# Token shift by products on TensorE in place of DMA, in the two local layers of an eight-core kernel

### Which function is being tuned?

```python
def shift_token(t):
    t1, t2 = jnp.split(t, 2, axis=-1)
    t2 = jnp.pad(t2, ((0, 0), (1, 0), (0, 0)))[:, :-1]
    return jnp.concatenate([t1, t2], axis=-1)

def _layer(x, wqkv, qs, ksc, wo, lg, lb, w1, b1, w2, b2):
    ...
    h = shift_token(x)
    qkv = h @ wqkv
    q, k, v = jnp.split(qkv, 3, axis=-1)
    ...
    q = l2norm(q) * qs
    k = l2norm(k) * ksc
    q, k = rotary_xpos(q, k)
    o = local_attention(q, k, v)
    ...
    x = x + o @ wo
    h = shift_token(x)
    mu = h.mean(-1, keepdims=True)
    var = h.var(-1, keepdims=True)
    h = (h - mu) / jnp.sqrt(var + 1e-05) * lg + lb
    h = h @ w1 + b1
    a, g = jnp.split(h, 2, axis=-1)
    h = a * jax.nn.gelu(g, approximate=False)
    x = x + h @ w2 + b2
    return x
```

### Which lines change?

The shifted half is made by TensorE in PSUM bank 0, columns 64 to 128: a product of a matrix with ones above its diagonal (`moved[:, 0]`) with the tile's second feature half, and, for tiles that aren't the first of their sequence, a product that brings the last row of the tile before to row 0 (`moved[:, 1]`). The two matrices, 128 KB, are a new constant loaded at the start. VectorE takes the statistics in two halves of 64 features, the first from x and the second from PSUM, and one aggregation of both; it normalizes in two halves as well. The step `shift` is first in TensorE's round; `spread` and `n` move ahead in VectorE's round, and `power` ahead in GpSimd's. The three DMAs, their buffers and semaphores are gone. The attention scores, which use bank 0 too, wait for the normalizing (`f_n`), and the second residual sum waits for the shift of the tile after it. Three waits for the constants, not shown, count one load more.

```diff
@@ -106,6 +106,7 @@
 
 
         ident = sb("ident", [P, P])
+        moved = sb("moved", [P, 2, P])
         identb = sb("identb", [P, P], BF16)
         local_mask = sb("local_mask", [P, 2, H1 // 2, SPAN], BF16)
         causal_mask = sb("causal_mask", [P, SHARERS * P], BF16)
@@ -629,6 +630,7 @@
             sync.dma_start(mine[:, :], T["c_mine"]).then_inc(ld_const, 16)
             sync.dma_start(rope_own[:, :, :, :], T["c_rope_own"]).then_inc(ld_const, 16)
             sync.dma_start(lower[:, :, :], T["c_lower"]).then_inc(ld_const, 16)
+            sync.dma_start(moved[:, :, :], T["c_moved"]).then_inc(ld_const, 16)
             for g in range(1, NP):
                 for j in (1, 0):
                     strips(sp, sync.dma_start, g, j)
@@ -659,7 +661,7 @@
         sq = [rb(f"b_sq{i}", [P, INNER]) for i in range(2)]
         t1 = [rb(f"b_t1{i}", [P, INNER]) for i in range(2)]
         t2 = [rb(f"b_t2{i}", [P, INNER]) for i in range(2)]
-        RS, RV, RR, RH = 4, 5, 3, 3
+        RS, RV, RR = 4, 5, 3
         ss = [rb(f"b_ss{i}", [P, 2 * H1]) for i in range(RS)]
         rr = [rb(f"b_r{i}", [P, 2, INNER]) for i in range(RR)]
         qT = [rb(f"b_qT{i}", [P, H1 // 2, P]) for i in range(2)]
@@ -673,9 +675,8 @@
         rdl = [rb(f"b_rd{i}", [P, H1]) for i in range(2)]
         ooT = [rb(f"b_oT{i}", [P, INNER // P, P]) for i in range(2)]
         last_rows = ooT[1]
-        hS = [rb(f"f_h{i}", [P, D]) for i in range(RH)]
-        zrow = rb("f_zero", [1, D // 2])
         nn = [rb(f"f_n{i}", [P, D]) for i in range(2)]
+        parts6 = [rb(f"f_six{i}", [P, 2, 6]) for i in range(2)]
         nT = [rb(f"f_nT{i}", [P, P]) for i in range(2)]
         gl = [rb(f"f_g{i}", [HCH, 3, P]) for i in range(2)]
         uT = [rb(f"f_u{i}", [HCH, 3, P]) for i in range(2)]
@@ -694,23 +695,21 @@
             return min(n, N)
 
 
-        PE_STEPS = (("x", 0), ("v", 1), ("kT", 2), ("q", 0), ("p0", 4), ("k", 0), ("p1", 4), ("down", 6),
+        PE_STEPS = (("shift", 5), ("x", 0), ("v", 1), ("kT", 2), ("q", 0), ("p0", 4), ("k", 0), ("p1", 4), ("down", 6),
                     ("scores", 2), ("n", 5), ("values", 4), ("qT", 1), ("up0", 5), ("out", 4), ("up1", 5))
         ACT_STEPS = (("x", 0), ("v", 1), ("kT", 2), ("q", 0), ("exp0", 3), ("k", 0), ("exp1", 3), ("out", 4),
                      ("qT", 1), ("gelu", 5))
-        DVE_STEPS = (("kk", 1), ("spread", 5), ("p0", 4), ("clip", 1), ("qq", 0), ("second", 6), ("n", 5), ("p1", 4),
+        DVE_STEPS = (("spread", 5), ("kk", 1), ("n", 5), ("p0", 4), ("clip", 1), ("qq", 0), ("second", 6), ("p1", 4),
                      ("y_spread", 6), ("q", 0), ("nT", 5), ("k", 0), ("sums", 3), ("masked", 2), ("first", 4),
                      ("maxima", 2), ("gated", 5), ("y", 6))
-        POOL_STEPS = (("k", 1), ("power", 5), ("keep", 4), ("norms", 1), ("kn", 1), ("y", 6), ("p0", 3), ("q", 0),
+        POOL_STEPS = (("power", 5), ("k", 1), ("keep", 4), ("norms", 1), ("kn", 1), ("y", 6), ("p0", 3), ("q", 0),
                       ("p1", 3))
 
 
-        va_in, va_sum, h_in, h_sum = [], [0] * RV, [], [0] * RH
+        va_in, va_sum = [], [0] * RV
         for n in range(N):
             va_sum[n % RV] += 16 * (2 if TILES[n][2] else 1)
             va_in.append(va_sum[n % RV])
-            h_sum[n % RH] += 16 * 2
-            h_in.append(h_sum[n % RH])
 
 
         b_xT, b_h, b_q, b_k, b_v = sem("b_xT"), sem("b_h"), sem("b_q"), sem("b_k"), sem("b_v")
@@ -724,8 +723,7 @@
                                                    sem("b_keep"), sem("b_zero"))
         b_masked, b_ssk = sem("b_masked"), sem("b_ssk")
         ld_va = [sem(f"ld_va{i}") for i in range(RV)]
-        ld_h = [sem(f"ld_h{i}") for i in range(RH)]
-        ld_edge = [sem(f"ld_edge{i}") for i in range(RH)]
+        b_sh = sem("b_sh")
         f_eps, f_rstd = sem("f_eps"), sem("f_rstd")
         f_n, f_nTT, f_nT, f_g, f_a = sem("f_n"), sem("f_nTT"), sem("f_nT"), sem("f_g"), sem("f_a")
         f_gelu, f_u, f_w2, f_res = sem("f_gelu"), sem("f_u"), sem("f_w2"), sem("f_res")
@@ -747,6 +745,18 @@
                 pe.wait_ge(b_res, max(n - 4, 0))
                 tr(bank[7][:, XT], x[:, t, :], ident[:, :]).then_inc(b_xT, 1)
 
+            def shift_rows(n):
+
+                b, l, j, t = tile(n)
+                half = D // 2
+                pe.wait_ge(b_masked, last(n + 3))
+                pe.wait_ge(ld_const, 16 * 7)
+                if j:
+                    mm(bank[0][:, half:D], moved[:, 1, :], x[:, t - 1, half:], start=True, stop=False)
+                pe.wait_ge(b_res, n + 1)
+                done = mm(bank[0][:, half:D], moved[:, 0, :], x[:, t, half:], start=not j, stop=True)
+                done.then_inc(b_sh, 1)
+
             def project_v(n):
 
                 b, l, j, t = tile(n)
@@ -797,6 +807,7 @@
                 pe.wait_ge(b_qTc, n + 1)
                 pe.wait_ge(b_kTc, n + 1)
                 pe.wait_ge(b_masked, n)
+                pe.wait_ge(f_n, max(n - 2, 0))
                 pe.wait_ge(a_dve, A_OVER + 1)
                 for p in range(H1 // 2):
                     for hp in range(2):
@@ -880,7 +891,7 @@
                         done = mm(bank[1][:, a * P:(a + 1) * P], last_rows[:, a, :], wout0, start=True, stop=True)
                     done.then_inc(a_later, 1)
 
-            STEP = {"x": turn_x, "q": project_q, "k": project_k, "v": project_v, "qT": turn_q, "kT": turn_k,
+            STEP = {"shift": shift_rows, "x": turn_x, "q": project_q, "k": project_k, "v": project_v, "qT": turn_q, "kT": turn_k,
                     "scores": scores, "p0": lambda n: turn_p(n, 0), "p1": lambda n: turn_p(n, 1), "values": values,
                     "out": out_proj, "n": turn_n, "up0": lambda n: up_proj(n, 0), "up1": lambda n: up_proj(n, 1),
                     "down": down_proj}
@@ -1082,7 +1093,8 @@
 
                 dv.wait_ge(f_rstd, n + 1)
                 dv.wait_ge(f_nTT, max(n - 1, 0))
-                normal(nn[n % 2][:, :], hS[n % RH][:, :], stat[n % 4]).then_inc(f_n, 1)
+                normal(nn[n % 2][:, 0:D // 2], x[:, tile(n)[3], 0:D // 2], stat[n % 4])
+                normal(nn[n % 2][:, D // 2:], bank[0][:, D // 2:D], stat[n % 4]).then_inc(f_n, 1)
 
             def y_spread(n):
 
@@ -1111,18 +1123,19 @@
 
                 t = tile(n)[3]
                 dv.wait_ge(f_w2, n + 1)
-                if n < N - 1:
-                    dv.wait_ge(ld_edge[n % RH], 16 * (n // RH + 1))
+                dv.wait_ge(b_sh, last(n + 2))
                 vec.tensor_tensor(x[:, t, :], bank[7][:, 3 * P:], x[:, t, :], ALU.add).then_inc(f_res, 1)
 
             def row_statistics(n):
 
-                dv.wait_ge(ld_h[n % RH], h_in[n])
-                if n:
-                    dv.wait_ge(ld_edge[(n - 1) % RH], 16 * ((n - 1) // RH + 1))
-                else:
-                    dv.wait_ge(b_zero, 2)
-                spread(hS[n % RH][:, :], stat[n % 4], f_eps)
+                dv.wait_ge(b_sh, n + 1)
+                st, two = stat[n % 4], parts6[n % 2]
+                vec.bn_stats(two[:, 0, :], x[:, tile(n)[3], 0:D // 2])
+                vec.bn_stats(two[:, 1, :], bank[0][:, D // 2:D]).then_inc(v_own, dv.up())
+                dv.wait_ge(v_own, dv.steps)
+                vec.bn_aggr(st[:, 6:8], two[:, :, :]).then_inc(v_own, dv.up())
+                dv.wait_ge(v_own, dv.steps)
+                vec.tensor_scalar(st[:, 9:10], st[:, 7:8], EPS, None, ALU.add).then_inc(f_eps, 1)
 
             def last_half(r, step):
                 if (r, step) == (1, "k"):
@@ -1152,8 +1165,6 @@
 
             gp.wait_ge(a_oT, len(UNITS))
             gps.memset(hTa[0][:, 0:1], 0.0).then_inc(b_zero, 1)
-            gps.memset(zrow[:, :], 0.0)
-            gps.memset(hS[0][0:1, D // 2:], 0.0)
             for i in range(2):
                 done = gps.memset(kT[i][:, :, 0:WIN], 0.0)
             done.then_inc(b_zero, 1)
@@ -1240,18 +1251,6 @@
                     sync.dma_start(va[i][P - BLK:, :, :], vv[i][0:BLK, :, :]).then_inc(ld_va[i], 16)
                     if j < TPB - 1:
                         sync.dma_start(va[i1][0:WIN, :, :], vv[i][P - WIN:, :, :]).then_inc(ld_va[i1], 16)
-                n = r - 4
-                if 0 <= n < N:
-                    b, l, j, t = tile(n)
-                    i, i1 = n % RH, (n + 1) % RH
-
-                    sp.wait_ge(b_res, n + 1)
-                    sp.wait_ge(f_n, max(n - RH + 2, 0))
-                    sync.dma_start(hS[i][:, 0:half], x[:, t, 0:half]).then_inc(ld_h[i], 16)
-                    sync.dma_start(hS[i][1:P, half:], x[0:P - 1, t, half:]).then_inc(ld_h[i], 16)
-                    if n < N - 1:
-                        sync.dma_start(hS[i1][0:1, half:], x[P - 1:P, t, half:] if j < TPB - 1 else zrow[:, :]).then_inc(
-                            ld_edge[n % RH], 16)
                 after(r)
 
 
@@ -1821,6 +1820,9 @@
     bf16 = mybir.dt.np(BF16)
     f = np.float32
     c = {"c_ident": np.eye(P, dtype=f), "c_identb": np.eye(P).astype(bf16)}
```

(5 more changed lines are left out.)

### What did one profiled run look like?

One profiled execution on the slowest core, in us unless ns is written; L12 is line 12 of the kernel. 1 busy time (PEld: TensorE's weight loads), 2 busy tenths in 40 slices (PEclk: granted clock), 3 DMA queues, 4 the chain that ended last, 5 costly groups with the idle time before them and its releaser, 6 DMA issues.

```text
span 503.4 us, 10859 instructions; the slowest of 8 cores (498.7 to 503.4 us)
## 1 busy us (share of the span) xinstructions
PE 445.1 (88%) x4036; PEld 276.0 (55%) x4036; DVE 390.1 (77%) x773; ACT 368.2 (73%) x833; POOL 195.9 (39%) x227
## 2 busy tenths in 40 slices
PE   5899999999999899997678899998989787879995
PEld 2253444444444344443346666666767676657995
DVE  3888888888887888507998999899998886686442
ACT  3468887788887587774397999999998797346451
POOL 8400000002110411006898888788886653220000
PEclk9989999999999899999899999999998898997999
DMA  5122224430000000001101110242444000000000
GB/s 137 25 50 50 50 50 132 128 144 31 1 2 1 0 2 1 2 1 42 43 22 29 26 30 19 52 122 80 140 111 110 19 8 8 10 1 1 1 7 5
DMA packets 23715, 21.29 MB, mean 42 GB/s; under 512 B 10020, under 2 KB 18896, under 8 KB 23280
## 3 DMA queue, kind: packets, MB, share of 16 engines
q1 hardware_dynamic: 23232, 20.42, 15.7%
q10 hardware_dynamic: 432, 0.20, 0.2%
HBM read 12.74 MB, written 0.13 MB: 26 GB/s over the span
## 4 chain that ended last, share of the span: by engine, by line
PE 46%; DVE 27%; DMA 12%; issue 7%; POOL 3%; ACT 2%; SPq 2%; POOLq 0%
PE psum L315 12%; DMA f_h<-x 11%; PE psum L285 11%; DVE a_mx L506 8%; PE psum L384 3%; PE psum L298 3%; DVE b_t L997 3%; DVE b_p L1054 2%; DVE b_pT L1045 2%; PE psum L1518 2%; PE psum L856 2%; DVE b_t L999 2%; SPq L1250 2%; DVE b_t L998 2%; PE psum L1529 1%
## 5 line engine op out<-in xcount | busy, mean ns | idle before, releaser
L506 DVE TENSOR_REDUCE a_mx<-psum 128x1 f32<-128x1024 f32 x128 | 154.8, 1223 | 29.6 <-PE psum L315 29.6
L416 ACT ACTIVATE a_p<-psum 128x512 f32<-128x512 f32 x256 | 139.3, 599 | 39.3 <-PE psum L298 29.5
L315 PE MATMUL psum<-a_k,a_q 64*128 64x512 f32 x256 | 94.0, 454 | 3.0 <-DVE a_mx L506 3.0
L298 PE MATMUL psum<-a_shifted,a_k 64*128 64x512 f32 x256 | 93.7, 445 | 0.2 <-ACT a_shifted L444 0.2
L285 PE MATMUL psum<-a_p,a_v 128*9 128x256 f32 x1024 | 79.5, 385 | 0.2 <-ACT a_oT L452 0.2
L315 PEld LDWEIGHTS psum<-a_k,a_q 64*128 64x128 f32 x256 | 38.8, 187 | 58.8 <-DVE a_mx L506 35.9
L556 POOL CAST a_nmax<-a_mx 128x8 fp32r<-128x8 f32 x16 | 3.2, 197 | 154.8 <-DVE a_mx L506 154.8
L924 ACT ACTIVATE b_p<-b_p,b_mx,b_ss 128x128 f32<-128x128 f32 x128 | 61.4, 482 | 1.1 <-DVE b_mx L1067 0.9
L1192 POOL TENSOR_TENSOR b_ss<-b_ss,minus_half 128x16 f32<-128x16 f32 x16 | 46.6, 2910 | 2.3 <-DVE b_ss L1014 1.5
L1180 POOL TENSOR_TENSOR b_r<-b_t 128x512 f32<-128x512 f32 x32 | 40.6, 1272 | 4.3 <-DVE b_t L999 4.3
L298 PEld LDWEIGHTS psum<-a_shifted,a_k 64*128 64x128 f32 x256 | 38.0, 185 | 6.3 <-ACT a_p L416 4.1
(11 more groups left out here) (215 smaller groups left out, 925.8 us busy)
## 6 DMA issues: line engine op xcount, KB each, us to landing
b_va<-b_v SPq DMA_DIRECT2D x30, 128.0 KB, 2.4
b_rot<-in_c_rot SPq DMA_DIRECT2D x2, 1024.0 KB, 8.7
b_kT<-in_fc_w SPq DMA_DIRECT2D x8, 256.0 KB, 3.4
b_wqkv<-in_wqkv SPq DMA_DIRECT2D x2, 768.0 KB
b_rot<-in_c_rope SPq DMA_DIRECT2D x1, 1024.0 KB, 6.4
a_k<-a_hi SPq DMA_DIRECT2D x28, 32.0 KB
a_q<-a_hi SPq DMA_DIRECT2D x28, 32.0 KB
b_wqkv<-in_proj_w SPq DMA_DIRECT2D x3, 256.0 KB, 3.4
```

The source lines that it names most:

```text
L298: mm(out, krows[g][rows, kt * P:(kt + 1) * P], shifted[u % 2][rows, :], start=True, stop=True).then_inc(a_soon, 1)
L315: done = mm(out[i], qrows[g][rows, q0:q0 + P], krows[g][rows, i * BANK:(i + 1) * BANK], start=True, stop=True)
L416: act.activation(probs[t % PROBS][:, :], out, ACTF.Exp, scale=1.0 / float(DH0) ** 0.5).then_inc(a_act, 1)
L506: vec.reduce_max(mx[u % 2][:, qt, hh:hh + 1], psum[:, 2 * (k % 2):2 * (k % 2) + 2, :].rearrange("p a k -> p (a k)"), AXX).then_inc(a_dve, 1)
```

### What were the times without the change?

| what | value |
|---|---|
| median of 3 runs | 509.33 us (509.23 to 509.44) |
| the profiled execution, its own time | 505.17 us |
| the profiled execution, span of the slowest core | 503.4 us (cores 498.7 to 503.4) |
| busy over the span: TensorE (PE), VectorE (DVE), ScalarE (ACT), GpSimd (POOL) | 88%, 77%, 73%, 39% |
| busy in 272 to 352 us: PE, DVE, ACT, POOL | 71.88, 75.01, 75.89, 65.21 of 80 us |
| busy in 403 to 442 us: PE, DVE, ACT, POOL | 30.77, 28.23, 26.72, 14.86 of 39 us |
| chain that ended last, by engine | PE 46%, DVE 27%, DMA 12%, issue 7%, POOL 3%, ACT 2%, SPq 2% |
| of it, DMA f_h<-x | 11% |
| that DMA's starts on the chain in two rounds that follow each other | 300.42 and 311.77 us, 11.35 us apart |
| statistics of the first and the last tile start at | 270.1 and 440.6 us |

### Did it help?

Run time went up by 1.1%.

The kernel with the change takes 515.4 us (513.09 to 516.51), against 509.23 us before (507.59 to 509.44); the ratio is 1.0111, with a 95% interval of 1.0082 to 1.014. It is slower by about 6 us. The profiled execution took 513.09 us, its slowest core's span is 511.3 us.

The account below looks back on a forecast made before the run. VectorE was taken to set the pace in the local layers, 11.35 us a round; gains of 2 us in eleven full rounds and 4 us in five thin ones make 6 us, giving 503.5 us, between 499.5 and 508.5.

Parts of the forecast that it names:

- The step that failed: VectorE's normalizing, following the statistics after one 0.6 us reduction while GpSimd's power takes 0.56 us: a possible wait of 0.1 us.
- the 0.19 us that two halves cost more than one: VectorE's normalizing in two halves: 0.19 us more, part of about 0.2 to 0.3 us with overlap.
- the shifted rows: VectorE, local layers: rows coming by DMA, its only wait for another party in a full round, 0.58 us idle there.
- The removed transfer: DMA of shifted rows to VectorE: 12.3 us idle over 16 tiles; removing it gains 6 us after added costs.
- the full rounds: About eleven rounds of VectorE, 0.6 us idle each: gain 0.2 us each after costs, 2 us in all.
- the thin ones: Five rounds where less work hides the transfer: 5.7 us idle, gain 0.8 us each, 4 us in all.
- this transfer of the wait: ScalarE already waits 0.22 us for the q product, so part of the gain goes over to that wait.
- the 0.25 us that it counted for the product on TensorE: TensorE's product needing the new residual stands ahead of the turn of x (0.33 us); counted as 0.25 us.
- The rival that was named: Shift's products ahead of x, v and q delay ScalarE 0.5 us in sixteen rounds: about 512.5 us; slower had chance 0.13.
- the forecast had 0.15: VectorE's statistics in two halves instead of one: 0.15 us more.

### Why was the prediction wrong?

The forecast was a gain of 6 us, to 503.5 us; the change cost about 6, and 515.4 us lies outside the range given.

**The main cause.** The new order of the lists lets VectorE normalize the first half, from x in SBUF to f_n in SBUF, while GpSimd runs an addition of two SBUF tensors; VectorE's instruction is held almost until the addition ends. It takes 1.25 us instead of 0.31 in 12 of 16 tiles. The eight full rounds from tile 1 to tile 9 take 96.27 us, against 90.38 before: 5.9 us, about as much as the whole loss. With GpSimd's power put back behind that addition, and nothing else changed, each took 0.314 to 0.316 us and the time fell from 515.4 to 504.2 us. With that half read from PSUM instead, in the order of the change, the normalizing of all 128 columns took 0.41 us beside the same addition, and the time was 505.2 us. In the kernel without the change, the power put ahead of the addition alone stretched the normalizing from 0.34 to 0.56 us and the time to 511.7 us.

The Trainium skill, "SBUF — State Buffer", section "Who interferes with whom", has this as a rule: VectorE's second pair of SBUF ports is GpSimd's only pair, one instruction has it for its whole length, and the other waits; `tensor_scalar` can run in a mode that uses both pairs, and an instruction outside such a mode with at most one SBUF input doesn't contend. The trace agrees for this addition: 1.25 us from SBUF, 0.41 from PSUM, both beside it.

**The step that failed.** The forecast priced the new place of the normalizing by what it waits for: it follows the statistics after one reduction of 0.6 us, GpSimd's power takes 0.56, so 0.1 us of waiting. That sum is right about the semaphores: in the 12 tiles VectorE is idle for less than 0.1 us before it. But for the instruction itself it allowed only the 0.19 us that two halves cost more than one, and put nothing for what runs beside it in its new place; the term left out measured 1.25 - 0.31 = 0.93 us in each of 12 rounds. GpSimd's next step after the power is the addition, and VectorE's next is the normalizing; once the power is done both can go, and they start 0.06 to 0.07 us apart in all 12. The timeline before had the sign of it in an instruction with two inputs in SBUF, 8 columns wide:

```profile
323.57 1.04 POOL L1172 TENSOR_TENSOR b_p<-b_p,b_rd 128x512 f32<-128x512 f32 x1
323.71 0.92 DVE L1067 SCALAR_TENSOR_TENSOR b_mx<-b_mx,b_ss 128x8 f32<-128x8 f32 x1
...
416.73 0.17 DVE L1067 SCALAR_TENSOR_TENSOR b_mx<-b_mx,b_ss 128x8 f32<-128x8 f32 x1
```

It takes 0.92 us, starting inside a GpSimd product and ending 0.02 us after it; in the last round, with no GpSimd instruction beside it, the same instruction takes 0.17 us. So the forecast's reading that the shifted rows are the only thing VectorE waits for in a full round saw idle time alone: 0.75 us more stood inside this instruction, where the transfer, under way until 326.56 us in that round, covered it.

**The removed transfer.** The forecast was that the wait for the shifted rows, 12.3 us of VectorE's idle time, is worth 2 us in the full rounds and 4 us in the thin ones. The shift on TensorE with the old lists took 502.27 us, against 508.71 for the kernel before in the same comparison, near the forecast. So this part came out in sum, but not in its shares, and that the sum came so near is in part luck. The eight full rounds gained nothing (90.38 us before, 90.51 with the shift alone), and tile 9 to tile 15 gained 2.7 us (67.08 to 64.39). The rest of the 6.4 us isn't located: the two profiled executions differ by 2.4 us only (505.17 and 502.77). Nor are the 2.7 us the transfer's for certain: from 372 to 440 us TensorE's granted clock was 0.92 to 0.97 on the cores before, and 0.97 on all with the shift alone (means over its two levels, 1.2 and 2.4 GHz).

In the full rounds another ring, a cycle of engines that wait for each other round by round, stands right behind VectorE's. The chain through a full round of the kernel after with GpSimd's power put back behind the addition (start us, us, what):

```profile
329.48 1.28 ACT L935
...
331.17 1.62 ACT b_p L935 x7
332.79 0.48 ACT b_sq L927
333.27 1.91 ACT b_p L935 x8
335.18 0.48 ACT b_oT L963
...
335.70 1.16 PE psum L850 x8
336.86 0.65 PE psum L867 x6
337.51 0.17 PE psum L755 x2
337.69 0.22 PE psum L757 x2
337.91 0.12 PE psum L746
338.02 0.86 PE psum L764 x2
338.88 0.44 PE psum L800 x4
339.32 0.88 PE psum L774 x2
...
340.83 1.28 ACT L935
```

ScalarE's exponentials release the output product, and TensorE then works without a gap through the shift (0.39 us), the turn of x and the products until ScalarE has its squares: 11.35 us from one table load to the next. VectorE's residual sum now waits up to 0.4 us a round for the output product. With the shift alone, in the old order of the lists, the chain stays on TensorE, from one turn of x to the next in 11.36 us, but for two steps of VectorE:

```profile
330.10 0.68 PE psum L878 x6
...
330.81 0.29 DVE x L1127
331.10 0.48 DVE f_n L1035 x2
...
331.63 1.10 PE psum L817 x32
...
337.06 0.17 PE psum L755 x2
337.23 0.22 PE psum L757 x2
337.45 0.11 PE psum L746
```

In both chains the shift itself adds 0.39 us to TensorE's part. So the round without the transfer is no shorter than the 11.30 us before; that these rings are what holds it there is read from the chains, and no run took TensorE's work away to show it. The forecast named this transfer of the wait, but left 0.2 us of gain a round that isn't there; the 0.25 us that it counted for the product on TensorE does not appear in its sum.

**The thin rounds with the change as made.** From tile 9 to tile 15 they lost 1.45 us (67.08 to 68.53) where 4 were to be gained. From 418 us on VectorE has no reduction left to put between the statistics and the normalizing, so it waits for the power in the open, as in this line of the timeline:

```profile
419.13 0.32 DVE L1035 TENSOR_SCALAR f_n<-x,stat 128x64 f32<-128x64 f32 x1 [0.66 <-POOL stat L1178]
```

That is 0.66 us in each of the last four tiles, where no addition runs beside the normalizing and it takes 0.31 or 0.32 us. The early normalizing isn't used there: TensorE's turn of it waits 1.70 us for the second residual sum in the round at 429 us. With the old lists VectorE has no wait for the power, and the four last rounds, tile 11 to tile 15, take 39.20 us, against 42.09 with the change and 41.57 before (medians of the cores). How much of the 2.9 us is due to the lists stays open: on the slowest cores TensorE's mean granted clock from 424 to 435 us and from 435 to 446 us was 0.88 and 0.81 of full speed with the change (means over both levels), and 1.00, the upper level, in both with the old lists.

**The rival that was named.** The strongest way to the other side was to be ScalarE, delayed 0.5 us a round by the products, with 512.5 us. That figure doesn't follow from its terms: sixteen rounds at 0.5 us are 8 us, which on top of the forecast give 511.5 us and on top of the time before 517.2 us. The time came out between these, for another reason: ScalarE's wait for the q product is 0.22 us before and after, and with the products in place but the old lists a round takes 11.31 us, against 11.30 before.

### What carries over to other kernels?

When a change moves an instruction in its engine's list, price it by what will run beside it, not only by what it waits for: look which GpSimd step is released together with it, and whether the VectorE instruction reads and writes SBUF. A VectorE instruction that ends within 0.1 us of a GpSimd one and takes several times its usual length has in all likelihood been held, though no view of waits shows idle time. Change the place of a computation and the order of the lists in separate runs; here the first gained 1.3% and the second lost all of it and more.

### What did the runs show of the hardware that was not expected?

- GpSimd's instructions differ as neighbours. The addition of 128x512 held VectorE's normalizing almost to its end, but GpSimd's power of 128x16, 2.91 us long, did not: with the shift alone the normalizing took 0.31 us in 12 tiles beside it, in one of them starting 0.03 us after the power. The Trainium skill's rule, "SBUF — State Buffer", section "Who interferes with whom", has the pair held for the whole of an instruction; for the addition the trace agrees, for the power it doesn't, and the measurement decides. GpSimd itself wasn't slowed in either: the addition took 1.26 us beside the held instruction and 1.27 without, the power 2.91.
- The hold ends before the GpSimd record does. The held normalizing ended 0.05 us after the addition where it takes 0.31 us alone, and 0.08 us after it where it takes 0.34 alone, so by these records it was let go about 0.26 us before the addition's end. That is why GpSimd's copy of 0.29 us, which started 0.08 us ahead of a normalizing of 0.32 us, shows nothing either way: a hold by it would be over by then.
- From SBUF to SBUF the normalizing of 64 columns takes 0.314 us and that of 128 takes 0.336, 0.3 ns for each column more; from PSUM it takes 0.33 to 0.34 and 0.41, 1.1 to 1.2 ns. The form that is quicker per column is the one that was held.
- Statistics of 64 columns take 0.21 us, of 128 columns 0.29, and two that follow each other start 0.13 us apart: the halves added less than 0.1 us, where the forecast had 0.15.
